# A two-attention network on eight cores: small VectorE steps go to GpSimd, a TensorE mask goes to VectorE, and a bias addition starts later

**Profile.** The page is one execution under the profiler, slowest core; times in us unless marked ns, Lnnn a source line. Parts: engine busy times, 40 slices in busy tenths (PEclk is TensorE's granted clock), DMA queues, the critical chain, the costliest instruction groups (busy, mean ns, idle before and its releaser), DMA issues. The chain is left out here.

```text
span 999.0 us, 22360 instructions; the slowest of 8 cores (990.3 to 999.0 us)
## 1 busy us (share of the span) xinstructions
PE 840.2 (84%) x8572; PEld 356.0 (36%) x8572; DVE 735.1 (74%) x1652; ACT 642.8 (64%) x817; POOL 449.8 (45%) x471
## 2 busy tenths in 40 slices
PE   3984799999999999999977573778998999998862
PEld 1552333333333333333223342333443444442441
DVE  5755878888888888888643977497877678872196
ACT  1345689999999999999874133424656565666511
POOL 7246757676767676766574100191111121222100
PEclk9897789999999999999999777967999999998876
DMA  7399785586856564650511413224116312202021
GB/s 172 40 229 248 125 125 90 96 120 103 135 83 104 95 86 88 94 88 13 114 32 49 131 43 87 74 42 122 30 29 153 54 22 37 54 14 61 13 81 49
DMA packets 70505, 85.57 MB, mean 86 GB/s; under 512 B 22898, under 2 KB 43298, under 8 KB 70175
## 3 DMA queue, kind: packets, MB, share of 16 engines
q1 hardware_dynamic: 66239, 80.47, 42.7%
q10 hardware_dynamic: 3664, 3.41, 1.1%
q0 software_dynamic: 496, 0.26, 0.1%
HBM read 60.75 MB, written 22.09 MB: 83 GB/s over the span
## 5 line engine op out<-in xcount | busy, mean ns | idle before, releaser
L1340 POOL TENSOR_TENSOR Anear<-Agates,tabs 128x484 f32<-128x484 f32 (+2 forms) x256 | 240.4, 941 | 124.0 <-DVE Asc L1513 118.6
L1408 ACT ACTIVATE Aprob<-Asc 128x1024 f32<-128x1024 f32 x256 | 261.1, 1020 | 18.6 <-DVE Asc L1513 16.5
L1513 DVE TENSOR_TENSOR Asc<-Asc,Anear 128x484 f32<-128x484 f32 (+2 forms) x256 | 155.8, 608 | 76.1 <-PE Asc L1582 71.3
L1443 DVE TENSOR_REDUCE Cmx<-Cmp 128x1 f32<-128x512 f32 (+3 forms) x276 | 173.5, 659 | 51.4 <-PE Cmp L1672 36.8
L1408 ACT ACTIVATE Cprob<-Csc 128x1024 f32<-128x1024 f32 (+4 forms) x176 | 150.0, 871 | 90.8 <-PE Csc L1574 90.4
L1715 PE MATMUL Aop<-Aprob,values 128*17 128x256 f32 x2048 | 160.3, 385 | 8.0 <-ACT Aprob L1408 6.4
L1439 DVE CUSTOM_DVE_ANT_0 Aabove<-Amp,Aabove 128x512 f32<-128x512 f32 x230 | 156.9, 682 | 4.5 <-PE Amp L1591 1.9
L1385 ACT ACTIVATE Aabove<-Amp 128x512 f32<-128x512 f32 x230 | 137.4, 597 | 32.6 <-PE Amp L1591 12.8
L1309 POOL TENSOR_SCALAR_AFFINE_SELECT Cprob<-Cprob 128x512 f32<-128x512 f32 x64 | 40.6, 635 | 211.3 <-ACT Cprob L1408 211.2
L1582 PE MATMUL Asc<-AQA,AKA 115*128 115x512 bf16 (+9 forms) x440 | 97.5, 325 | 3.2 <-ACT Aprob L1408 3.0
L1715 PE MATMUL Cop<-Cprob,next_v 128*17 128x128 f32 (+1 forms) x1728 | 94.7, 318 | 1.1 <-POOL Cprob L1309 1.1
(11 more groups left out here) (264 smaller groups left out, 1229.5 us busy)
## 6 DMA issues: line engine op xcount, KB each, us to landing
Agates<-gate SPq DMA_DIRECT2D x16, 1024.0 KB, 9.9
AQA<-q SPq DMA_DIRECT2D x35, 128.0 KB
o<-group_out SPq DMA_DIRECT2D x64, 64.0 KB, 2.1
item<-o SPq DMA_DIRECT2D x4, 1024.0 KB, 5.6
tabs<-skew SPq DMA_DIRECT2D x32, 121.0 KB, 5.3
AKA<-k SPq DMA_DIRECT2D x30, 128.0 KB
CQA<-q SPq DMA_DIRECT2D x30, 128.0 KB
q<-parts SPq DMA_DIRECT2D x4, 768.0 KB, 6.9
```

What stands on the lines that cost most here:

```text
L1340: pool.tensor_tensor(near[:, u % 2, 0:hi - lo], gates[:, g, lo:hi], tabs[:, hg * G + g, place], ALU.mult).then_inc(s_prod, 1)
L1408: act.activation(prob[:, j % 2, heads[0]:heads[-1] + 1, lo:], score_view(u, heads, lo), ACT.Exp).then_inc(s_exp, 1)
L1443: vec.reduce_max(mx[:, n % 2, lo // BANK, heads[0]:heads[-1] + 1, i], max_bank(n, u)[:, 0:len(heads) * (hi - lo)].rearrange("p (g c) -> p ...
L1513: vec.tensor_tensor(sc[:, u % 2, lo:hi], sc[:, u % 2, lo:hi], near[:, u % 2, 0:hi - lo], ALU.add).then_inc(s_near, 1)
```

**Timings so far.**

| | before |
|---|---|
| time, median of 3 | 999.65 us (998.95 to 1000.14) |
| profiled execution: its time, span | 1001.0 us, 999.0 us |
| spans of the eight cores | 990.3 to 999.0 us |
| busy, share of span | PE 84%, VectorE 74%, ScalarE 64%, GpSimd 45% |
| A, 200 to 300 us: PE, VectorE, ScalarE, GpSimd busy | 98.4, 85.7, 93.9, 72.6 us |
| C, 700 to 750 us: the same | 48.7, 40.4, 29.8, 8.9 us |
| granted TensorE clock, 200 to 500 us | 1.00 of full speed |
| A, mean on VectorE: L1132, L1135, L1138, L1141 (inverse parts) | 644, 892, 635, 647 ns |
| A, mean on VectorE: L1459, L1461, L1463, L1467, L1469 (maxima parts) | 572, 192, 191, 313, 268 ns |
| C, mean on VectorE: the same inverse steps L1132, L1135, L1138, L1141 | 165, 181, 171, 181 ns |
| A, fused add and max (L1439), and its accumulator read | 682, 82 ns |
| C, reduce of 128x512 (L1443) | 684 ns |
| C, 700 to 900 us: VectorE waits for TensorE's max scores | 41.1 us |
| C, 700 to 900 us: TensorE's weight loads wait for VectorE's maxima | 17.7 us |

**Computes.**

```python
# x: 16 sequences x 1024 tokens x 256 channels, float32; H = 16 heads of D = 16
x = x + attention_a(layernorm(x))   # full softmax attention with a gated relative-position bias
x = x + ffn(layernorm(x))           # int8-quantised 256x256 product
x = x + attention_b(layernorm(x))   # latent q/kv with RoPE, 4 kv heads, causal softmax
x = x + ffn(layernorm(x))

# attention_a
scores = einsum("bhid,bhjd->bhij", q, k) * scale + gate_out * pos_bias
out = softmax(scores) @ v ; return out @ Wo.T + bo
# attention_b
scores = where(causal, -inf, einsum("bqhd,bkhd->bhqk", q, k) * scale)
out = softmax(scores) @ v ; return out @ Wout + bout
```

**Modification.** Four things. In A, inverse steps 1 to 4 and all five maxima-part steps of groups after the first run on GpSimd, each behind one of its bias products. In C, max units of one head that end on the diagonal (16 of a group's 38, groups after the first) lose TensorE's mask matmul; VectorE adds a stored mask tile in a fused add and max. One more load fetches that tile. In M, GpSimd's bias additions for the second sequence wait until the first half of `yT` is written.

```diff
         parts_left = middle_and_tail(nc, "M", a, ident, identb, eps, qw, rs, a["x"], residual, o1, i1, 1, x2,
                                      (q2, k2, early_group, operands), B, shared, first_rest, life)
         second_rest = attend(nc, "C", B, life, ident, identb, q2, k2, operands[1], o2, i2, shared, early_group,
-                             parts_left, (a["wout"], a["bout"]), following_residual=(residual, x2))
+                             parts_left, (a["wout"], a["bout"]), selectors=(None, a["mask"]),
+                             following_residual=(residual, x2))
         middle_and_tail(nc, "T", a, ident, identb, eps, qw, rs, x2, residual, o2, i2, 2, out,
                         None, B, shared, second_rest)
...
         if not causal:
             DA = [early[3] if n == 0 else sb(f"DA{n}", [EVEN_ROW, G, N // 2], BF16) for n in range(SETS)]
             above = sb("above", [P, 2, N // 2], F32)
+        else:
+            later = sb("later", [P, BANK], F32)
+            masked_scores = sb("masked_scores", [P, 2, BANK], F32)
...
+        def masked_by_vector(n, u):
+            i, heads, _, hi = todo_m[u]
+            return n > 0 and len(heads) == 1 and hi == (i + 1) * P
...
-        def invert(vec, n, step):
+        def invert(eng, n, step):
             if step == 0:
...
+        def first_part(eng, n):
+            whole = mx[:, n % 2]
+            flat = whole[:, 0].rearrange("p g i -> p (g i)")
+            eng.wait_ge(s_max, MAX_0 + MU * (n + 1))
+            if causal:
+                eng.tensor_tensor(whole[:, 0, :, NT // 2:], whole[:, 0, :, NT // 2:], whole[:, 1, :, NT // 2:],
+                                  ALU.max).then_inc(s_m, 1)
+                eng.wait_ge(s_m, M_STEPS * n + 1)
+            if not isinstance(n, int) or n > 0:
+                eng.wait_ge(s_mT, n)
+            if n == 1:
+                eng.wait_ge(s_m, M_STEPS)
+            eng.tensor_tensor(mneg[:], zeros[:], flat, ALU.subtract).then_inc(s_m, 1)
+            eng.wait_ge(s_m, M_STEPS * (n + 1) - 4)
+            eng.tensor_tensor(mparts[:, 0], mneg[:], zeros[:], ALU.add).then_inc(s_m, 1)
+            eng.wait_ge(s_m, M_STEPS * (n + 1) - 3)
+            eng.tensor_tensor(mrest[:], mneg[:], mparts[:, 0], ALU.subtract).then_inc(s_m, 1)
+        def finer_parts(eng, n):
+            eng.wait_ge(s_m, M_STEPS * (n + 1) - 2)
+            eng.tensor_tensor(mparts[:, 1], mrest[:], zeros[:], ALU.add).then_inc(s_m, 1)
+            eng.wait_ge(s_m, M_STEPS * (n + 1) - 1)
+            eng.tensor_tensor(mparts[:, 2], mrest[:], mparts[:, 1], ALU.subtract).then_inc(s_m, 1)
...
+                if causal:
+                    sp.dma_start(later[:, BANK - P:], selectors[1]).then_inc(s_set, 16)
...
                         pool.tensor_tensor(near[:, u % 2, 0:hi - lo], gates[:, g, lo:hi], tabs[:, hg * G + g, place],
                                            ALU.mult).then_inc(s_prod, 1)
+                        if u > SU // 2:
+                            invert(pool, n, u - SU // 2)
+                        if u == TURN_AT + 2 and not final:
+                            first_part(pool, n + 1)
+                            finer_parts(pool, n + 1)
                         if g == G - 1 and j > 0 and after_next:
...
+                    if masked_by_vector(n, u):
+                        vec.wait_ge(s_max, MAX_0 + MU * n + u - 1)
+                        vec.tensor_tensor_reduce(out=masked_scores[:, u % 2, 0:hi - lo], in0=max_bank(n, u)[:, 0:hi - lo],
+                                                 in1=later[:, BANK - (hi - lo):], scale=1.0, scalar=LOWEST,
+                                                 op0=ALU.add, op1=ALU.max,
+                                                 accum_out=mx[:, n % 2, lo // BANK, heads[0], i:i + 1]).then_inc(s_max, 1)
+                        return
                     vec.reduce_max(mx[:, n % 2, lo // BANK, heads[0]:heads[-1] + 1, i],
...
                 vec.memset(zeros[:], 0.0).then_inc(s_ones, 1)
-                vec.wait_ge(s_ones, 2)
+                if causal:
+                    vec.memset(later[:, 0:BANK - P], 0.0).then_inc(s_ones, 1)
+                vec.wait_ge(s_ones, 3 if causal else 2)
                 for u in range(MU):
                     max_unit(0, u)
-                first_part(0)
-                finer_parts(0)
+                first_part(vec, 0)
+                finer_parts(vec, 0)
...
+                if causal:
+                    vec.wait_ge(s_set, 16 * SETS)
                 for u in range(AT_FIRST):
...
-                            if not final and i == TURN_AT + 1:
-                                first_part(n + 1)
-                            if not final and i == TURN_AT + 2:
-                                finer_parts(n + 1)
...
                         if causal and not final and i == TURN_AT:
-                            first_part(n + 1)
-                            finer_parts(n + 1)
-
-                        invert(vec, n, i - SU // 2)
+                            first_part(vec, n + 1)
+                            finer_parts(vec, n + 1)
+                        invert(vec, n, i - SU // 2 if causal or i == SU // 2 else -1)
                         if not causal and n > 0 and i in (2, 4):
...
-                        if hi == (i + 1) * P:
+                        if hi == (i + 1) * P and not masked_by_vector(n, u):
                             x = pe.matmul(bank[:, base + hi - P:base + hi], identb[:], maskb[:], start=False,
                                           stop=True, skip_group_check=True)
...
-                pe.wait_ge(s_set, 16 * (SETS - 1))
+                pe.wait_ge(s_set, 16 * (SETS if causal else SETS - 1))
...
                 if following:
-                    for b in range(B):
-                        for half in range(1 - b, 2):
-                            residual.add_bias(pool, shared, turn, b, half)
+                    residual.add_bias(pool, shared, turn, 0, 1)
+                    pool.wait_ge(s_yT, 1)
+                    for half in range(2):
+                        residual.add_bias(pool, shared, turn, 1, half)
                     low_parts(0)
```

More of the change, by code:

```diff
@@ L1121, in max_bank @@
             return mp[:, at] if at < 2 else sc[:, at // 2 - 1, half] if at < 6 else op[:, half]
-        def invert(vec, n, step):
+        def invert(eng, n, step):
             if step == 0:
-                vec.wait_ge(s_den, DEN_0 + 16 * n)
-                vec.wait_ge(s_i, I_0 + 3 * 16 * n)
-                vec.reciprocal(iden[:, 0], den[:]).then_inc(s_inv, 1)
+                eng.wait_ge(s_den, DEN_0 + 16 * n)
+                eng.wait_ge(s_i, I_0 + 3 * 16 * n)
+                eng.reciprocal(iden[:, 0], den[:]).then_inc(s_inv, 1)
@@ L1130, in invert @@
             elif step == 1:
-                vec.wait_ge(s_inv, 5 * n + 1)
-                vec.tensor_copy(iparts[:, 0], iden[:, 0]).then_inc(s_inv, 1)
+                eng.wait_ge(s_inv, 5 * n + 1)
+                eng.tensor_copy(iparts[:, 0], iden[:, 0]).then_inc(s_inv, 1)
             elif step == 2:
-                vec.wait_ge(s_inv, 5 * n + 2)
-                vec.tensor_tensor(iden[:, 1], iden[:, 0], iparts[:, 0], ALU.subtract).then_inc(s_inv, 1)
+                eng.wait_ge(s_inv, 5 * n + 2)
@@ L1136, in invert @@
+                eng.tensor_tensor(iden[:, 1], iden[:, 0], iparts[:, 0], ALU.subtract).then_inc(s_inv, 1)
             elif step == 3:
-                vec.wait_ge(s_inv, 5 * n + 3)
-                vec.tensor_copy(iparts[:, 1], iden[:, 1]).then_inc(s_inv, 1)
+                eng.wait_ge(s_inv, 5 * n + 3)
+                eng.tensor_copy(iparts[:, 1], iden[:, 1]).then_inc(s_inv, 1)
             elif step == 4:
-                vec.wait_ge(s_inv, 5 * n + 4)
-                vec.tensor_tensor(iparts[:, 2], iden[:, 1], iparts[:, 1], ALU.subtract).then_inc(s_inv, 1)
+                eng.wait_ge(s_inv, 5 * n + 4)
@@ new lines, in invert @@
+                eng.tensor_tensor(iparts[:, 2], iden[:, 1], iparts[:, 1], ALU.subtract).then_inc(s_inv, 1)
+        def first_part(eng, n):
[15 more added lines that the diff above has]
+            eng.tensor_tensor(mrest[:], mneg[:], mparts[:, 0], ALU.subtract).then_inc(s_m, 1)
@@ L1445, in max_unit @@
                                    AX_X).then_inc(s_max, 1)
[L1448 to L1469, removed]
                 def copy_turned(n):
```

**Forecast.** It took a ring of TensorE, ScalarE and VectorE to bound the first attention, VectorE the middle, and TensorE to set the causal pace where its saving counts. Gains of 8, 1.5 and 1 us gave 999.65 minus 10.5, about 989 us, range 981 to 997.

**After the run.** New time over old: 0.9874, so faster.

| | before | after |
|---|---|---|
| undisturbed runs, us | 999.65, 1000.14, 998.95 | 983.17, 983.27, 994.09 |
| median over all runs of the comparison | 999.89 (4 runs) | 988.68 (4 runs) |
| ratio of the undisturbed runs, 95% interval | | 0.9874 [0.9837, 0.9911] |
| profiled execution: time, span | 1001.0, 999.0 us | 994.09, 992.4 us |

One run of each side was disturbed (1043.62 and 1033.87 us) and is in the medians of 4, but not in the ratio. The kernel is 1.26% faster, about 12.6 us. The profiled execution of after is the slowest of its three. Core 4, the last to end, came to the first attention late (131.9 us after its start, the median of the cores is 124.7) and took 410.8 us for it, where the median is 405.2; its granted clock of TensorE was 0.75 from 130 to 180 us (core 6: 0.96). Core 5 is like it (127.3 and 412.1 us). These two cores ended 4 to 18 us behind the other six.

A forecast was written before the change was run, and what follows sets the result against it.

The forecast's parts named there:

- First attention, 8 us from seven groups at 1.1 us: First attention: inverse steps and maxima parts leave VectorE, gaining 1.1 us in each of seven groups or so, about 8 us.
- 0.7 forecast: First attention: the four inverse steps lie on the ring of TensorE, ScalarE and VectorE, priced at 0.7 us a group.
- 0.4 forecast: First attention: the maxima parts stand ahead of an addition that ScalarE waits for, priced at 0.4 us a group.
- GpSimd has room for nine short steps: First attention: GpSimd, 73% busy and one product ahead, should fit nine short steps a group into its slack.
- Middle, 1.5 us: 1.8 or 2.6 us freed, less what later VectorE work may lose: Middle: moving GpSimd's bias additions frees 1.8 us, perhaps 2.6 with the scale step; counted as 1.5 us.
- The deduction: Middle: later VectorE work may be held up instead, so only 1.5 us of the 1.8 to 2.6 us is counted.
- Causal attention, 1 us: 7 us for TensorE less 11 us for VectorE: Causal attention: TensorE's gain of about 7 us and VectorE's cost of 11 us nearly cancel; 1 us gained is counted.
- TensorE's term: Causal attention: 112 mask matmuls fewer at 0.06 us each, about 7 us, where TensorE sets the pace.
- VectorE's price: Causal attention: longer masked reduces and waits for the forerunner cost about 0.1 us times 112, 11 us.
- the 41 us: Causal attention: VectorE, 80% busy, has waits of 41 us in 200.
- The strongest way to a slower kernel, 1006 us: GpSimd's products come late and VectorE's longer max units stretch causal groups: about 1006 us; slower by over 0.2%, chance 0.08.
- Neither half: Slower case: GpSimd's short steps cost far more than VectorE's, making products late; every causal group stretches by half a microsecond.

**Why the prediction was right in its sum, and where its terms were off.**

The main cause of the 12.6 us is in the first attention: the small steps that cut inverses and maxima into bf16 parts were held up on VectorE by GpSimd's long bias products. On VectorE the four inverse steps took 635 to 892 ns; on GpSimd they take 210 to 246 ns, and with the maxima parts a group fell from 51.9 to 50.5 us. The first attention alone changed gave a ratio of 0.9926, 7.4 us of 12.6. For the four inverse steps a run shows that being held up, and not the work, was the cost: they stayed on VectorE as one-input reductions (which leaves two subtractions out), took 181 ns each beside the same products, and the group fell to 51.1 us, exactly as with these four steps on GpSimd. For the maxima parts no run parts the two. The traces point the same way: of the five steps only those that start beside a product are long (0.63 and 0.33 us against 0.19), and by their means (572, 192, 191, 313 and 268 ns, against 192 in the causal attention) they were held up by 0.58 us a group, an estimate, where the group gained 0.6 us.

The Trainium skill says why in "SBUF — State Buffer", section "Who interferes with whom": VectorE has one pair of SBUF ports of its own and one that it shares with GpSimd, and the shared pair is an exclusive lock; casts and `tensor_scalar` can use it in their two-port modes, an operation with two SBUF inputs contends with a GpSimd instruction that reads SBUF, and a `tensor_reduce` on this chip never contends. The traces agree at these points: casts 635 and 644 ns, subtractions 892 and 647 ns, reductions 181 ns, and subtractions at 0.19 us where GpSimd was idle.

Point by point:

- *First attention, 8 us from seven groups at 1.1 us.* Right in place and mechanism, and the total was close: 7.9 us in the median of the cores. The size of one group was a little low. With the inverse steps alone on GpSimd a group gained 0.8 us (0.7 forecast), and the maxima parts gave the other 0.6 us (0.4 forecast). Added up from the shortest time of each group over the eight cores, the stage gained 8.8 us. What hid this in the total is a stand of TensorE in one group: on four of the eight cores one of the later groups took 51.3 to 51.9 us instead of 50.5. So the nearness of the 8 us is in part luck. The stand is told below.
- *GpSimd has room for nine short steps.* Right but for a small rest: its busy time rose from 72.6 to 78.4 us in 100, and its products kept 941 ns. On core 6, from 200 to 500 us, VectorE stood idle 63.1 us ahead of its additions; 60.1 of them ended with TensorE and 2.2 with a product of GpSimd, a wait that the kernel before doesn't list.
- *Middle, 1.5 us: 1.8 or 2.6 us freed, less what later VectorE work may lose.* The deduction was a wrong step. Nothing later was held up: the operand clamp takes 0.69 us beside GpSimd's addition and 0.68 without; its input comes from PSUM. From the first scaled heads to the first FFN scaling the stretch fell from 30.6 to 27.9 us in the whole change and to 28.4 us with the bias change alone (medians of the cores). What core 6 showed before, 1.8 us on the quotients and 0.8 us on the scale step, was only one of the places: on core 0 the shift took 2.30 us (0.17 undisturbed) and the normalisation 3.47 us (1.38), 4.2 us together. With this part alone the kernel took 0.9976 [0.9957, 0.9996] of the time before, 2.4 us less, and the middle 135.9 us instead of 138.2.
- *Why the middle of the whole change shows only 0.6 us.* In its profiled execution TensorE had a lower granted clock later in the middle: 0.66 on four of the eight cores between the second FFN scaling and the first causal maximum, and on two of eight before. These four cores take 43.4 to 43.5 us for that stretch, and the one core at 0.80 takes 39.9 us. The same low clock stands on two to five cores in kernels whose middle is unchanged, so the change isn't shown to cause it.
- *Causal attention, 1 us: 7 us for TensorE less 11 us for VectorE.* This was the step that failed most. As written, the two terms make a loss of 4 us, and nothing in the prediction turns that into a gain of 1 us. The stage gained 4.2 us. TensorE's term was too large: a mask matmul is worth 0.04 us and not the 0.06 us by which it starts behind its neighbour (a group without the 16 masks: 31.2 instead of 31.8 us). VectorE's price, put at 11 us over all, cost the stage nothing: with the mask on VectorE the group takes 31.2 us, and with no mask at all, neither on TensorE nor on VectorE, also 31.2 us. VectorE does take about 0.08 us more for each masked unit, but this fell into its waits for TensorE. On core 6 these were 41.1 us in 200 before, 33.9 with no mask and 23.9 with the mask on VectorE. The prediction named the 41 us and still set VectorE's price against the gain.
- *The strongest way to a slower kernel, 1006 us.* Neither half came: GpSimd's short steps take 210 to 255 ns, and the causal group became shorter by 0.6 us.

So the sum, 989 us, came near (the ratio makes it 987.1 us), but not because each term was right. The gain in the causal attention was put 3 us too small, and the part of the middle's gain that the whole kernel shows is smaller than forecast. The three runs that stand behind the ratio spread from 983.17 to 994.09 us. In the longest of them, core 4 came 7 us late to the first attention and had a low granted clock early in it (0.75 from 130 to 180 us, 0.96 on core 6); no run here shows that the change caused this.

**What to carry to other kernels.**

- Compare the mean of each small VectorE instruction between a stage where GpSimd is busy and one where it is idle. If the same 128x32 step takes 892 ns here and 181 ns there, it is held up; move it to GpSimd, move GpSimd's work to where VectorE reads PSUM, or, where the step is only a copy or a cast, write it as a one-input reduction (181 ns here). A subtraction has two inputs and can't be written so.
- Work given to an engine can cost the stage nothing where it fits into the waits that the engine has there (here about 10 us out of 34 in 200). Look at those waits in the stage itself; to price both ends of such an exchange, run the kernel with the work left out altogether.

**What the runs showed of the hardware that was not expected.**

- A VectorE reduction of 128x32 elements is not held up by a GpSimd `tensor_tensor` (0.18 us in the middle of a product of 1.04 us), while a cast of the same size averages 644 ns and a subtraction 892 ns there. A subtraction of that size takes 0.19 us in the same stage when it falls between two products.
- Even a 128x8 VectorE operation with two SBUF inputs can take 2.30 us instead of 0.17: it waited out a whole bias addition of GpSimd that had begun 0.07 us before.
- TensorE can stand still in the middle of a row of sums that wait for nothing that the profile shows. In the group of the 51.9 us on core 2 of after, the eight sums of a step were split; the rows say "issue" (nothing that the profile shows):

```profile
308.48 0.62 PE L1741 MATMUL Aop<-Aprob,values 128*17 128x256 f32 x6
...
309.85 0.59 PE L1741 MATMUL Aop<-Aprob,values 128*17 128x256 f32 x2 [0.75 <-issue]
309.85 0.10 PEld L1741 LDWEIGHTS Aop<-Aprob,values 128*17 128x17 f32 x1 [1.24 <-issue]
```

  The next scores came 1.34 us late. The change isn't needed for it. With only the inverse steps moved, a later group is longer by 0.4 to 1.8 us on all eight cores, and in the kernel before on one core; but with only the middle of the kernel changed, and the first attention as before, three cores have such a group, and on one of them TensorE stands still in the same row of sums for 1.93 us and the group takes 55.0 us instead of 51.9. What TensorE waited for was not tried and stays open.
